# Clearing causal probabilities on GpSimd instead of masking scores on TensorE, and joining two projection phases, in a decoder layer

## The chip, the cores and the metric

One Trainium2 chip, one of its cores. The metric is the device time of one execution in microseconds (us). A core has TensorE (matmuls, PE in the profile, with its weight loads as PEld), VectorE (DVE), ScalarE (ACT), GpSimd (POOL) and SyncE (SP), which here only issues transfers.

## What is computed

A decoder layer over x of 4 sequences of 1024 tokens and 512 features, all in float32:

```python
x = x + causal_self_attention(layernorm(x))            # 16 heads of 32
x = x + cross_attention(layernorm(x), ctx) + b_o       # ctx: 4 x 2048 x 512
x = x + moe(x)                                         # 4 experts, the best 2 for a token

# in the self attention
scores = einsum('bhqd,bhkd->bhqk', q, k) * scale
scores = where(key > query, -inf, scores)
out = softmax(scores) @ v
# after it
x = x + out @ output_proj.T
Q = layernorm(x) @ W_q                                 # the queries of the cross attention
```

## The kernel before

The layer is a row of phases, each a block of its own in which every engine has a program in a fixed order, and all engines meet between two phases: `project` "qkv1" (layernorm, queries, keys, values), `attend` "self", `project_out` "out1" (output projection and residual), `project` "q2" (layernorm and queries of the cross attention), `project` "kv2" (its keys and values), `attend` "cross", `finish`, and `experts`. A projection splits both operands in a high and a low part (ScalarE writes the high one, VectorE the difference) and makes 12 matmuls of 512 columns for a tile of 128x512. The phases out1, q2 and kv2 each begin with a block of its own, `load_weights`: load the weights, turn them if need be, split them.

`attend` "self" handles four heads at a time. A round has 12 steps, and there are 16 rounds (4 passes of 4). A step is one block of 512 queries against one set of 128 keys. The first query block has the steps that are called A0 to A3 here, the second B0 to B7. A0 to A3 and B4 to B7 lie on the diagonal: there the queries begin at `first(e)`, so that these steps are 512, 384, 256 and 128 columns wide. The maximum of each row is found ahead from scores of their own (`score`, L708 and its mask L711, VectorE L881). For each step and head, `shift` (L720) makes the scores less their maximum with the keys on the partitions; on the diagonal a second matmul of 128 columns in bf16, identity by `mask_t`, adds -2^127 above the diagonal (L723). ScalarE takes the exponential into `probs` (L832), which has four buffers.

PE's order: in every step the shifts of four heads with scores between them; behind the second head of an even step `values` (L736) of the two steps before, and behind the second head of an odd step `sums` (L747) of the steps e-3 and e-2, of those only that PE sums itself. So the values of A0, A1 come in A2, of A2, A3 in B0, of B4, B5 in B6, and of B6, B7 in A0 of the next round. `sums` of A0 to A3, B3 and B7 are PE's. GpSimd sums the others into `partial` (L663 for B0 with B1, L665 for B2, B4, B5, B6), and `partial_sums` (L754) takes that over in the next round. GpSimd's order is by step too: `scale` (L671, the division by the sum) of a block that ended six steps ago, so at B1 and at B5, then the step's `add`. Each instruction of it waits until all four exponentials of its step are done.

In `project` "q2" VectorE makes the statistics (L258, L263, L266), GpSimd 1/sqrt (L243), VectorE the normalised tile (L273); PE turns it (L356), ScalarE and VectorE split it (L324, L279), PE multiplies (L373), and L336 and L290 take the result out in two parts. In `project_out` the split is L1002 and L1016, the matmuls L1048, the residual L1032.

Of the kernel before, what the change touches and what calls it, by code (L numbers as in the profile page):

```python
# [17 lines left out]
P = 128  # L18
# [117 lines left out]
def project(nc, name, src, chunks, norm, weights, outs, ident, neg_half):  # L136
# [6 lines left out]
    with ExitStack() as ctx:  # L143
        sb = lambda n, shape, dt=F32: ctx.enter_context(nc.sbuf_tensor(f"{name}_{n}", shape, dt))
        sig = lambda n, per, credit=0, step=1: Signal(nc, ctx, f"{name}_{n}", per, credit, step)
        w_hi = sb("w_hi", [P, len(weights), KT, D], F32R)
        w_lo = sb("w_lo", [P, len(weights), KT, D], F32R)
# [11 lines left out]
        load_weights(nc, f"{name}_w", weights, w_hi, w_lo, ident, first_loads)  # L159
# [45 lines left out]
        def _(sp):  # L205
# [22 lines left out]

            for s in range(4):
                stored[s].give_credit(sp)  # L230
# [155 lines left out]
def attend(nc, name, q_parts, k_parts, v, out_t, keys, causal, ident, ident_b, mask, mask_t, ones):  # L386
# [87 lines left out]

    adds = [e for e in pooled if steps[e][2] > 0]
# [58 lines left out]
    with ExitStack() as ctx:  # L534
# [33 lines left out]
        pv_done = sig("pv_done", NE, PB)  # L568
        pool_added = sig("pool_added", NADD, NADD)
# [74 lines left out]
        def _(pool):  # L644
# [21 lines left out]

# [17 lines left out]
        def _(pe):  # L684
# [239 lines left out]
def project_out(nc, name, attn_t, weight, bias, residual, out, ident):  # L924

    with ExitStack() as ctx:
        sb = lambda n, shape, dt=F32: ctx.enter_context(nc.sbuf_tensor(f"{name}_{n}", shape, dt))
        sig = lambda n, per, credit=0, step=1: Signal(nc, ctx, f"{name}_{n}", per, credit, step)
        w_hi = sb("w_hi", [P, 1, KT, D], F32R)
        w_lo = sb("w_lo", [P, 1, KT, D], F32R)  # L930
        a_in = sb("a_in", [P, 2, KT, CH])
        res = sb("res", [P, 2, TPC, D])
        a_loaded = [sig(f"a_loaded{u}", 1, step=16) for u in range(2)]
        res_loaded = [sig(f"res_loaded{u}", 1, step=16) for u in range(2)]
        attn_v = attn_t.rearrange("(b g) p t -> b p g t", g=HG)
        res_v = residual.rearrange("(c t p) d -> c p t d", p=P, t=TPC)


        def load_attention(sp, it, u):
            b, half = (it, u) if u < 2 else (it + 1, u - 2)  # L940
            sp.dma_start(a_in[:, half], attn_v[b, :, :, half * CH:(half + 1) * CH]).then_inc(a_loaded[half].sem, 16)

        def load_residual(sp, it, u):
            b, half = (it, u) if u < 2 else (it + 1, u - 2)
            sp.dma_start(res[:, half], res_v[b * 2 + half]).then_inc(res_loaded[half].sem, 16)

        def first_loads(sp):
            for u in range(2):
                load_attention(sp, 0, u)
                load_residual(sp, 0, u)  # L950

        load_weights(nc, f"{name}_w", [weight], w_hi, w_lo, ident, first_loads)
        a_hi = sb("a_hi", [P, 2, KT, CH], F32R)
        a_lo = sb("a_lo", [P, 2, KT, CH], F32R)
        row = sb("row", [P, D])
        y = sb("y", [P, 2, TPC, D])
        acc = [ctx.enter_context(nc.psum_tensor(f"{name}_acc{n}", [P, D], F32)) for n in range(4)]
        row_loaded = sig("row_loaded", 0)
        biased = sig("biased", 2)
        hi_ready = sig("a_hi_ready", 2)  # L960
        lo_ready = sig("a_lo_ready", 2, 2)
        acc_ready = sig("acc_ready", 8, 16)
        added = sig("added", 8, 16)
        stored = [sig(f"stored{u}", 1, 1, step=16) for u in range(2)]
        block = ctx.enter_context(nc.Block())

        def passes(eng, chunk):

            with eng.Fori(0, BATCH - 1) as it:
                for u in range(2):  # L970
                    chunk(it, u, True)
            for u in range(2):
                chunk(BATCH - 1, u, False)

        out_v = out.rearrange("(c t p) d -> c p t d", p=P, t=TPC)

        @block.sync
        def _(sp):
            for u in range(2):
                stored[u].give_credit(sp)  # L980
            if bias is not None:
                sp.dma_start(row[:, :], bias.rearrange("(o d) -> o d", o=1).to_broadcast([P, D])).then_inc(row_loaded.sem, 16)

            def chunk(it, u, more):
                if more:
                    sp.wait_ge(lo_ready.sem, lo_ready.at(it, u + 1))
                    load_attention(sp, it, u + 2)
                sp.wait_ge(added.sem, added.at(it, 4 * (u + 1)))
                sp.dma_start(out_v[it * 2 + u], y[:, u]).then_inc(stored[u].sem, 16)
                if more:  # L990
                    load_residual(sp, it, u + 2)

            passes(sp, chunk)
            for u in range(2):
                sp.wait_ge(stored[u].sem, stored[u].at(BATCH, 0))

        @block.scalar
        def _(act):
            def split_hi(it, u):
                act.wait_ge(a_loaded[u % 2].sem, a_loaded[u % 2].at(it, u // 2 + 1))  # L1000
                act.wait_ge(acc_ready.sem, acc_ready.at(it, 4 * (u - 1)))
                nc.scalar.activation(a_hi[:, u % 2], a_in[:, u % 2], ACT.Copy).then_inc(hi_ready.sem, 1)  # L1002

            split_hi(0, 0)
            passes(act, lambda it, u, more: split_hi(it, u + 1) if more or u == 0 else None)

        @block.vector
        def _(dve):
            lo_ready.give_credit(dve)
            added.give_credit(dve)  # L1010
            if bias is not None:
                dve.wait_ge(row_loaded.sem, 16)

            def split_lo(it, u):
                dve.wait_ge(hi_ready.sem, hi_ready.at(it, u + 1))
# [904 lines left out]
```

## Time and profile before

| what | value |
|---|---|
| median of 3 runs | 4449.33 us (4442.33 to 4449.73) |
| the profiled execution: time, span | 4446.99 us, 4445.3 us |
| PE, DVE, ACT, POOL busy | 4010.5, 2727.0, 2095.5, 2589.9 us |
| mean granted clock of TensorE | 0.94 |
| phase "self" (first score to last store) | about 341 to 1070 us |
| phases "out1", "q2" (first load to first load of the next) | 1071.7 to 1185.7, 1185.7 to 1334.3 us |
| start of "kv2" to its first matmul | 1334.3 to 1347.7 us |

A busy time is the sum over an engine's instructions. The granted clock is a share of full speed: 1 is 2.4 GHz and 0.5 is 1.2 GHz. The phases lie one behind the other, so a time won or lost in one is one of the whole.

### The profile page before, as it was taken

Reading aid. Unit: us, or ns where it says so; the run is one execution under the profiler, and the core shown is the slowest. Engines: PE = TensorE matmul, PEld = TensorE weight load, DVE = VectorE, ACT = ScalarE, POOL = GpSimd, SP = SyncE. Lnnn points to the kernel's source line nnn. Section 1 sums busy time; section 2 is a strip of 40 time slices with the busy share of each in tenths; the row PEclk is TensorE's granted clock in tenths of the full one; section 3 lists DMA queues with packets and bytes.
Section 4 is the critical chain, followed back from the end, with each engine's and each line's share of the span. In section 5 each row is a group of like instructions: output and inputs, shape, how many; then the busy total and the mean of one; then the engine's idle time right before and its main releaser. Section 6 shows DMA issues by size and latency. Waiting matters only on the chain. (4 is left out here: it accounts for less than half of the span.)

```text
span 4445.3 us, 60825 instructions
## 1 busy us (share of the span) xinstructions
PE 4010.5 (90%) x21522; PEld 2473.0 (56%) x21522; DVE 2727.0 (61%) x4963; ACT 2095.5 (47%) x3870; POOL 2589.9 (58%) x963
## 2 busy tenths in 40 slices
PE   6997999997788998999999999999999967349997
PEld 5874555554676886444444444444444445238885
DVE  4435777772453334877777777777777525336765
ACT  2112555553122111566666666666666634226665
POOL 0003455454000001699999999999999935618887
PEclk8996999998898998899999999999999978669998
DMA  4546454422555556122222222222222036434444
GB/s 145 179 156 145 107 113 90 107 48 87 206 193 180 174 171 170 34 58 58 58 58 58 58 58 58 58 58 58 58 58 58 6 144 137 76 105 81 80 83 62
DMA packets 275062, 432.66 MB, mean 97 GB/s; under 512 B 31689, under 2 KB 132041, under 8 KB 268618
## 3 DMA queue, kind: packets, MB, share of 16 engines
q1 hardware_dynamic: 251050, 390.23, 33.6%
q0 software_dynamic: 19776, 36.85, 4.9%
q8 instruction: 157, 2.57, 0.3%
q10 hardware_dynamic: 3968, 2.10, 0.2%
q14 instruction: 111, 0.91, 0.1%
HBM read 258.57 MB, written 170.52 MB: 97 GB/s over the span
## 5 line engine op out<-in xcount | busy, mean ns | idle before, releaser
L881 DVE TENSOR_REDUCE cross_neg_max<-cross_scores 128x1 f32<-128x512 f32 x2048 | 1264.8, 676 | 396.0 <-PE cross_scores L708 395.9
L665 POOL TENSOR_TENSOR cross_partial<-cross_partial,cross_probs 128x2048 f32<-128x2048 f32 x320 | 1465.6, 4580 | 66.7 <-ACT cross_probs L832 29.6
L832 ACT ACTIVATE cross_probs<-cross_shifted 128x512 f32<-128x512 f32 x2048 | 1074.1, 606 | 742.3 <-PE cross_shifted L720 707.6
L708 PE MATMUL cross_scores<-cross_k_stack,cross_q_stack 96*128 96x512 f32 x2048 | 875.9, 437 | 39.7 <-DVE cross_neg_max L881 27.4
L720 PE MATMUL cross_shifted<-cross_q_stack,cross_k_stack 98*128 98x512 f32 x2048 | 850.7, 420 | 13.9 <-ACT cross_probs L832 6.1
L720 PEld LDWEIGHTS cross_shifted<-cross_q_stack,cross_k_stack 98*128 98x128 f32 x2048 | 387.1, 190 | 385.5 <-issue 233.6
L708 PEld LDWEIGHTS cross_scores<-cross_k_stack,cross_q_stack 96*128 96x128 f32 x2048 | 395.2, 193 | 286.6 <-DVE cross_neg_max L881 224.1
L832 ACT ACTIVATE self_probs<-self_shifted 128x512 f32<-128x512 f32 (+3 forms) x768 | 358.8, 492 | 348.4 <-PE self_shifted L723 266.9
L881 DVE TENSOR_REDUCE self_neg_max<-self_scores 128x1 f32<-128x512 f32 (+3 forms) x768 | 388.0, 547 | 187.1 <-PE self_scores L708 96.2
L736 PE MATMUL cross_out<-cross_probs,cross_v 128*32 128x512 f32 x4096 | 492.7, 598 | 0.0
L708 PE MATMUL self_scores<-self_k_stack,self_q_stack 96*128 96x512 f32 (+3 forms) x768 | 308.3, 423 | 21.0 <-DMA self_k_stack<-k_hi 9.8
L720 PE MATMUL self_shifted<-self_q_stack,self_k_stack 98*128 98x512 f32 (+3 forms) x768 | 299.2, 408 | 11.8 <-issue 11.1
L665 POOL TENSOR_TENSOR self_partial<-self_partial,self_probs 128x2048 f32<-128x2048 f32 (+1 forms) x64 | 239.5, 3742 | 52.7 <-ACT self_probs L832 48.0
L647 POOL MEMSET cross_neg_max<- 128x128 f32 x1 | 0.2, 210 | 440.7 <-POOLq L1848 440.7
L736 PEld LDWEIGHTS cross_out<-cross_probs,cross_v 128*32 128x32 f32 x4096 | 106.7, 109 | 230.2 <-issue 178.0
L720 PEld LDWEIGHTS self_shifted<-self_q_stack,self_k_stack 98*128 98x128 f32 x768 | 151.1, 198 | 110.9 <-issue 77.9
L663 POOL TENSOR_TENSOR cross_partial<-cross_probs 128x2048 f32<-128x2048 f32 x32 | 146.6, 4580 | 111.7 <-ACT cross_probs L832 111.6
L708 PEld LDWEIGHTS self_scores<-self_k_stack,self_q_stack 96*128 96x128 f32 x768 | 159.4, 208 | 48.6 <-DVE self_neg_max L881 29.9
L901 DVE RECIPROCAL cross_inv<-cross_sum_sb 128x64 f32<-128x64 f32 x256 | 136.7, 538 | 67.5 <-ACT cross_sum_sb L818 67.5
L1228 POOL DMA_INDIRECT lists<-finish_pairs,finish_place x128 | 137.2, 1072 | 69.8 <-issue 43.3
L671 POOL TENSOR_TENSOR self_mixed<-self_out_sb,self_inv 128x512 f32<-128x512 f32 x32 | 40.9, 1278 | 228.9 <-issue 228.9
L1730 ACT ACTIVATE experts_t<-experts_t,experts_neg_mean,experts_rstd 128x512 f32<-128x512 f32 x140 | 106.5, 808 | 97.2 <-DVE experts_neg_mean L1807 86.1
(268 smaller groups left out, 6113.9 us busy)
## 6 DMA issues: line engine op xcount, KB each, us to landing
cross_k_stack<-k_hi SPq DMA_DIRECT2D x30, 1024.0 KB, 20.0
kv_x_in<-in_ctx SPq DMA_DIRECT2D x16, 1024.0 KB, 5.5
k_hi<-kv_out_hi SPq DMA_DIRECT2D x64, 256.0 KB, 2.6
k_lo<-kv_out_lo SPq DMA_DIRECT2D x64, 256.0 KB, 3.2
v<-kv_out_n SPq DMA_DIRECT2D x64, 256.0 KB, 2.3
cross_v<-v SPq DMA_DIRECT2D x32, 512.0 KB, 25.1
self_q_stack<-q_hi SPq DMA_DIRECT2D x30, 512.0 KB, 6.9
self_k_stack<-k_hi SPq DMA_DIRECT2D x30, 512.0 KB, 15.2
```

Of the source, the lines that this page charges most:

```text
L647: pool.memset(neg_max[:, :, :, :], 3.0e38).then_inc(filled.sem, 1)
L663: nc.gpsimd.tensor_tensor(total, probs[:, (e - 1) % PB, :, :], own, ALU.add).then_inc(pool_added.sem, 1)
L665: nc.gpsimd.tensor_tensor(total, total, own, ALU.add).then_inc(pool_added.sem, 1)
L671: nc.gpsimd.tensor_tensor(mixed[:, q % 2], out_sb[:, q % 2], inv[:, :], ALU.mult).then_inc(scaled.sem, 1)
L708: mm = nc.tensor.matmul(scores[at][:, 0:width], q_st[0:96, w, h, q0:q0 + P], k_st[0:96, w, h, half * WIDE:half * WIDE + width], start=True ...
L720: mm = nc.tensor.matmul(shifted[n % SHIFTED][:, f:], k_st[0:98, w, h, kt * P:(kt + 1) * P], q_st[0:98, w, h, qb * QB + f:(qb + 1) * QB], s ...
L736: mm = nc.tensor.matmul(out_ps[32 * h:32 * h + 32, f:], v_sb[:, w, kt, 32 * h:32 * h + 32], probs[:, e % NE % PB, h, f:], start=kt == 0, s ...
L832: nc.scalar.activation(probs[:, e % NE % PB, h, f:], shifted[n % SHIFTED][:, f:], ACT.Exp).then_inc(exped.sem, 1)
L881: nc.vector.tensor_reduce(neg_max[:, q % 2, column(a), half:half + 1], scores[n % (SLOTS * ROUNDS) % AHEAD][:, 0:width], AX.X, ALU.max, ne ...
L901: nc.vector.reciprocal(inv[:, cols], sum_sb[:, cols]).then_inc(inverted.sem, 1)
L1228: pool.indirect_dma_start(lists, bass.IndirectOffsetOnAxis(place[:, t, e:e + 1], 0), pairs[:, t, e, :], None).then_inc(listed, 16)
L1730: nc.scalar.activation(dst[:, t], dst[:, t], ACT.Identity, scale=rstd[:, n, t:t + 1], bias=neg_mean[:, n, t:t + 1]).then_inc(ready, 1)
```

## The change

In "self" the mask matmul on the shifted scores goes (L723, four for each diagonal step, 512 in all), so that the exponentials above the diagonal are no longer zero. A new instruction of GpSimd for each diagonal step, `clear`, sets them to zero in `probs`, on the 128 columns that begin at `first(e)`, for four heads at once. It waits for the step's exponentials. In GpSimd's order it stands behind that step's `scale` and ahead of its `add`. `values`, `sums` and `add` of a diagonal step now wait for its `clear`.

"out1" and "q2" become one phase, `bridge`. The output of the first stays in the chip as the input of the second, is stored as x1 nonetheless, and PE's order puts the output projection of chunk c+2 between the turns of chunk c, ahead of the queries of chunk c. The weights of the output projection are split in four pieces. The normalisation is ScalarE's. The high and low parts of the weights of "kv2" are made in the bridge as well, behind chunks 2 and 4, and kept, so that "kv2" begins with its own input loads and has no `load_weights`.

```diff
@@ attend
+    def cleared_until(e):
+        return sum(d <= e % NE for d in diagonals) + e // NE * len(diagonals)
...
             def add(it, e):
                 n, q = adds.index(e), qindex(e)
                 pool.wait_ge(exped.sem, exped.at(it, 4 * (e + 1)))
+                if on_diagonal(e):
+                    pool.wait_ge(cleared.sem, cleared.at(it, cleared_until(e)))
...
+            def clear(it, e):
+                pool.wait_ge(exped.sem, exped.at(it, 4 * (e + 1)))
+                block = probs[:, e % NE % PB, :, first(e):first(e) + P]
+                pool.affine_select(out=block, in_=block, compare_op=ALU.is_ge, fill=0.0, base=0,
+                                   pattern=[[0, 4], [1, P]], channel_multiplier=-1).then_inc(cleared.sem, 1)
...
                     if (e >= SCALE_LAG or not begins) and ends_block(e - SCALE_LAG):
                         scale(it, qindex(e - SCALE_LAG))
+                    if on_diagonal(e):
+                        clear(it, e)
                     if e in adds:
                         add(it, e)
...
-                                      q_st[0:98, w, h, qb * QB + f:(qb + 1) * QB], start=True, stop=not on_diagonal(e))
-                if on_diagonal(e):
-                    mm = nc.tensor.matmul(shifted[n % SHIFTED][:, f:f + P], ident_b[:, :], mask_t[:, :], start=False, stop=True)
+                                      q_st[0:98, w, h, qb * QB + f:(qb + 1) * QB], start=True, stop=True)
...
             def values(it, e):
                 pe.wait_ge(exped.sem, exped.at(it, 4 * (e + 1)))
+                if on_diagonal(e % NE):
+                    pe.wait_ge(cleared.sem, cleared.at(it, cleared_until(e)))
...
             def sums(it, e):
+                if on_diagonal(e % NE):
+                    pe.wait_ge(cleared.sem, cleared.at(it, cleared_until(e)))
@@ project
-        load_weights(nc, f"{name}_w", weights, w_hi, w_lo, ident, first_loads)
+        if not split:
+            load_weights(nc, f"{name}_w", weights, w_hi, w_lo, ident, first_loads)
@@ bridge, PE
+            pe.wait_ge(raw_loaded[0], 16)
+            for k in range(KT):
+                for m in range(KT):
+                    mm = nc.tensor.transpose(q_acc[k][:, m * P:(m + 1) * P], raw[:, 0, m, k * P:(k + 1) * P], ident[:, :])
+                mm.then_inc(w_turned, 1)
+            pe.wait_ge(ow_lo_ready, KT)
+            for t in range(2 * TPC):
+                project_tile(t // TPC, t % TPC)
+            for c in range(CHUNKS):
+                for t in range(TPC):
+                    turn_tile(c, t)
+                    if t and c + 2 < CHUNKS:
+                        project_tile(c + 2, t - 1)
+                if c + 2 < CHUNKS:
+                    project_tile(c + 2, TPC - 1)
+                pe.wait_ge(lo_ready, TPC * (c + 1))
+                if c == 0:
+                    pe.wait_ge(qw_lo_ready, 1)
+                for n in range(HG):
+                    queries(c, n)
@@ bridge, ACT
+            def attention_high(c):
+                act.wait_ge(a_loaded[c % 2], 16 * (c // 2 + 1))
+                after(act, acc_ready, TPC * c)
+                nc.scalar.activation(a_hi[:, :, :], a_in[:, c % 2], ACT.Copy).then_inc(a_hi_ready, 1)
...
+            for c in range(CHUNKS):
+                after(act, q_ready, HG * c)
+                for t in range(TPC):
+                    act.wait_ge(turned_ready, TPC * c + t + 1)
+                    nc.scalar.activation(xt_hi[:, :, t * P:(t + 1) * P], turned[t % 2][:, :, :], ACT.Copy).then_inc(hi_ready, 1)
+                if c + 1 < CHUNKS:
+                    normalise(c + 1)
+                if c + 3 < CHUNKS:
+                    attention_high(c + 3)
+                if c in (2, 4):
+                    next_high(c // 2 - 1)
+                for n in range(HG):
+                    act.wait_ge(q_ready, HG * c + n + 1)
+                    after(act, q_stored[n], 32 * c)
+                    nc.scalar.activation(out_hi[:, n], q_acc[n][:, :], ACT.Copy, scale=q_scale).then_inc(out_hi_ready, 1)
@@ bridge, DVE
+            for c in range(CHUNKS):
+                for t in range(TPC):
+                    dve.wait_ge(hi_ready, TPC * c + t + 1)
+                    nc.vector.tensor_tensor(xt_lo[:, :, t * P:(t + 1) * P], turned[t % 2][:, :, :],
+                                            xt_hi[:, :, t * P:(t + 1) * P].bitcast(F32), ALU.subtract).then_inc(lo_ready, 1)
+                    if t == 0 and c + 1 < CHUNKS:
+                        variance(c + 1)
+                    if t and c + 2 < CHUNKS:
+                        add_projection(c + 2, t - 1)
@@ bridge, SP
+            sp.dma_start(raw[:, 0], weight_rows(out_w)).then_inc(raw_loaded[0], 16)
+            load_attention(0)
+            load(0)
+            sp.dma_start(raw[:, 1], weight_rows(q_w)).then_inc(raw_loaded[1], 16)
...
+            for c in range(CHUNKS):
+                sp.wait_ge(added, TPC * (c + 1))
+                sp.dma_start(tiles_of(x1)[c], x_in[:, c % 3]).then_inc(x_stored[c % 3], 16)
+                if c + 3 < CHUNKS:
+                    load_attention(c + 3)
+                    load(c + 3)
```

## Rows read from the trace of the kernel before

**Rows 1.** Stretch, length, busy of PE, PEld, DVE, ACT, POOL, clock, DMA share, GB/s.
```profile
393.00:1055.00 662.00, 648.90 (x4870) 353.01 (x4873) 463.62 (x872) 385.31 (x830) 344.95 (x109) 0.99 0.38 85
1072.00:1182.00 110.00, 93.41 (x400) 77.06 (x400) 41.66 (x41) 17.09 (x9) 0.00 (x0) 0.91 0.67 231
1182.00:1334.00 152.00, 113.40 (x512) 90.44 (x512) 81.87 (x169) 37.90 (x65) 8.08 (x8) 0.87 0.51 178
```

**Rows 2.** GpSimd in time: start, us, line, out<-in, xcount, idle before and its releaser.
```profile
542.80 4.58 POOL L663 TENSOR_TENSOR self_partial<-self_probs 128x2048 f32<-128x2048 f32 x1 [0.81 <-ACT self_probs L832]
...
626.10 4.57 POOL L663 TENSOR_TENSOR self_partial<-self_probs 128x2048 f32<-128x2048 f32 x1 [0.82 <-ACT self_probs L832]
638.61 4.57 POOL L665 TENSOR_TENSOR self_partial<-self_partial,self_probs 128x2048 f32<-128x2048 f32 x1 [3.23 <-ACT self_probs L832]
...
644.36 6.00 POOL L665 TENSOR_TENSOR self_partial<-self_partial,self_probs 128x1536 f32<-128x1536 f32 x2
```

**Rows 3.** TensorE in order of time, the values of B4, B5 and of B6, B7.
```profile
642.46 1.71 PE L736 MATMUL self_out<-self_probs,self_v 128*32 128x512 f32 x16
...
647.39 0.23 PE L723 MATMUL self_shifted<-mask_t,ident_b 128*128 128x128 bf16 x1
647.43 0.36 PE L708 MATMUL self_scores<-self_k_stack,self_q_stack 96*128 96x256 f32 x1
...
647.79 0.86 PE L736 MATMUL self_out<-self_probs,self_v 128*32 128x256 f32 x16
```

**Rows 4.** TensorE in order of time, a masked score ahead of two unmasked matmuls.
```profile
624.91 0.47 PE L720 MATMUL self_shifted<-self_q_stack,self_k_stack 98*128 98x512 f32 x1
625.23 0.40 PE L708 MATMUL self_scores<-self_k_stack,self_q_stack 96*128 96x512 f32 x1
625.46 0.40 PE L720 MATMUL self_shifted<-self_q_stack,self_k_stack 98*128 98x512 f32 x1
```

**Rows 5.** ScalarE: an exponential of A1; TensorE: the values of A0, A1.
```profile
611.78 0.87 ACT L832 ACTIVATE self_probs<-self_shifted 128x384 f32<-128x384 f32 x2
...
613.07 1.71 PE L736 MATMUL self_out<-self_probs,self_v 128*32 128x512 f32 x16
```

**Rows 6.** GpSimd's groups by line and shape: busy us, mean ns, idle before.
```profile
L1232 POOL MEMSET finish_bias_lo<- 128x512 f32 x1 | 0.5, 534 | 0.0
L1251 POOL TENSOR_SCALAR_AFFINE_SELECT finish_earlier<-finish_earlier 128x64 f32<-128x64 f32 x1 | 0.4, 373 | 0.0
L65 POOL TENSOR_SCALAR_AFFINE_SELECT ident<-ident 128x128 f32<-128x128 f32 x1 | 0.3, 292 | 0.0
L56 POOL MEMSET ident<- 128x128 f32 x1 | 0.2, 205 | 0.3 <-POOLq L1911 0.3
```

**Rows 7.** Short waits of TensorE and the clock behind them, by stretch.
```profile
1242.00:1245.30 3.30, 3.15 (x10) 2.67 (x11) 2.68 (x6) 0.60 (x1) 0.00 (x0) 0.50 0.51 189
1245.30:1250.00 4.70, 4.70 (x24) 3.81 (x23) 1.29 (x2) 1.09 (x2) 0.00 (x0) 1.00 0.75 253
1024.50:1030.20 5.70, 5.70 (x24) 2.08 (x28) 0.63 (x1) 2.20 (x5) 0.00 (x0) 0.50 0.00 0
392.50:405.60 13.10, 13.10 (x51) 7.61 (x55) 6.01 (x11) 5.12 (x10) 0.00 (x0) 0.50 0.98 197
```

**Rows 8.** The wait of TensorE ahead of the first of these stretches, in order of time.
```profile
1242.15 1.11 PE L356 MATMUL q_turned<-ident,q_x_n 128*128 128x128 f32 x4 [2.34 <-DVE q_x_n L273]
```

**Rows 9.** The start of out1, and one tile of q2, in order of time.
```profile
1080.79 1.88 ACT L124 ACTIVATE out_w_hi<-out_w_turned 128x2048 fp32r<-128x2048 f32 x1 [17.02 <-PE out_w_turned L107]
...
1087.52 4.49 DVE L1016 TENSOR_TENSOR out_a_lo<-out_a_in,out_a_hi 128x2048 fp32r<-128x2048 f32 x2 [2.46 <-ACT out_a_hi L1002]
...
1219.56 0.60 PE L356 MATMUL q_turned<-ident,q_x_n 128*128 128x128 f32 x4
1219.91 1.17 PE L373 MATMUL q_acc<-q_xt_hi,q_w_hi 128*128 128x512 f32 x4
...
1222.80 0.60 PE L356 MATMUL q_turned<-ident,q_x_n 128*128 128x128 f32 x4
```

More of the change, by code:

```diff
@@ L133, in _, with project @@
                                         ALU.subtract).then_inc(lo_ready, 1)
-def project(nc, name, src, chunks, norm, weights, outs, ident, neg_half):
+def project(nc, name, src, chunks, norm, weights, outs, ident, neg_half, split=None):
     NOUT = 4 * len(weights)
@@ L227, in chunk @@
                         sp.dma_start(rows, out_n[:, s].rearrange("p (h d) -> p h d", h=HG)).then_inc(stored[s].sem, 16)
+            if split:
+                first_loads(sp)
             for s in range(4):
@@ L473, in attend @@
     NSUM = len(summed)
+    diagonals = [e for e in range(NE) if on_diagonal(e)]
+    NCLEAR = max(1, len(diagonals))
     adds = [e for e in pooled if steps[e][2] > 0]
@@ L921, in _, with bridge @@
             passes(dve, one_pass)
-def project_out(nc, name, attn_t, weight, bias, residual, out, ident):
+def bridge(nc, name, attn_t, out_w, residual, x1, q_w, q_out, q_scale, next_w, next_hi, next_lo, ident, neg_half):
+    CHUNKS = BATCH * SEQ // CH
     with ExitStack() as ctx:
         sb = lambda n, shape, dt=F32: ctx.enter_context(nc.sbuf_tensor(f"{name}_{n}", shape, dt))
-        sig = lambda n, per, credit=0, step=1: Signal(nc, ctx, f"{name}_{n}", per, credit, step)
-        w_hi = sb("w_hi", [P, 1, KT, D], F32R)
-        w_lo = sb("w_lo", [P, 1, KT, D], F32R)
-        a_in = sb("a_in", [P, 2, KT, CH])
-        res = sb("res", [P, 2, TPC, D])
-        a_loaded = [sig(f"a_loaded{u}", 1, step=16) for u in range(2)]
-        res_loaded = [sig(f"res_loaded{u}", 1, step=16) for u in range(2)]
-        attn_v = attn_t.rearrange("(b g) p t -> b p g t", g=HG)
[L936 to L975, printed above, removed]
@@ new lines, in bridge @@
+        stats = sb("stats", [P, TPC, 6])
+        mean_var = sb("mean_var", [P, TPC, 2])
+        var_eps = sb("var_eps", [P, TPC])
+        rstd = sb("rstd", [P, TPC])
+        shift = sb("shift", [P, TPC])
+        xt_hi = sb("xt_hi", [P, KT, CH], F32R)
+        xt_lo = sb("xt_lo", [P, KT, CH], F32R)
+        out_hi = sb("out_hi", [P, HG, CH], F32R)
+        out_lo = sb("out_lo", [P, HG, CH], F32R)
+        turned = [ctx.enter_context(nc.psum_tensor(f"{name}_turned{n}", [P, KT, P], F32)) for n in range(2)]
@@ new lines, in bridge @@
+        next_lo_ready = sem("next_lo_ready")
+        a_loaded = [sem(f"a_loaded{u}") for u in range(2)]
+        loaded = [sem(f"loaded{u}") for u in range(3)]
+        a_hi_ready = sem("a_hi_ready")
+        a_lo_ready = sem("a_lo_ready")
+        acc_ready = sem("acc_ready")
+        added = sem("added")
+        chain = sem("dve_chain")
+        var_ready = sem("var_ready")
+        rooted = sem("rooted")
+        scaled = sem("scaled")
+        normed = sem("normed")
+        turned_ready = sem("turned_ready")
@@ L977, in _, with after @@
+        weight_rows = lambda w: w.rearrange("(k p) n -> p k n", p=P)
+        def after(eng, semaphore, value):
+            if value > 0:
+                eng.wait_ge(semaphore, value)
         @block.sync
         def _(sp):
[L979 to L991, printed above, removed]
@@ L993, in _, with load_attention, load @@
-            passes(sp, chunk)
-            for u in range(2):
-                sp.wait_ge(stored[u].sem, stored[u].at(BATCH, 0))
+            def load_attention(c):
+                after(sp, a_lo_ready, c - 1)
+                sp.dma_start(a_in[:, c % 2], attn_v[c // 2, :, :, c % 2 * CH:(c % 2 + 1) * CH]).then_inc(a_loaded[c % 2], 16)
+            def load(c):
+                if c >= 3:
+                    sp.wait_ge(x_stored[c % 3], 16 * (c // 3))
+                    sp.wait_ge(normed, TPC * (c - 2))
+                sp.dma_start(x_in[:, c % 3], tiles_of(residual)[c]).then_inc(loaded[c % 3], 16)
@@ new lines, in turn_tile, with queries @@
+            def turn_tile(c, t):
+                pe.wait_ge(normed, TPC * c + t + 1)
+                after(pe, lo_ready, TPC * c + t - 1)
+                for k in range(KT):
+                    mm = nc.tensor.transpose(turned[t % 2][:, k, :], x_n[:, c % 2, t, k * P:(k + 1) * P], ident[:, :])
+                mm.then_inc(turned_ready, 1)
+            def queries(c, n):
+                after(pe, out_lo_ready, HG * (c - 1) + n + 1)
+                i = 0
+                for w, part in ((qw_hi, xt_hi), (qw_hi, xt_lo), (qw_lo, xt_hi)):
+                    for k in range(KT):
+                        mm = nc.tensor.matmul(q_acc[n][:, :], w[:, k, n * P:(n + 1) * P], part[:, k, :], start=i == 0, stop=i == 11)
+                        i += 1
+                mm.then_inc(q_ready, 1)
```

193 lines of the change are left out of this document (145 added, 48 removed).

## The prediction

> **What bounds it now.** I first read the busy time by stretch, to see where each part of the change lies [rows 1]. The self attention is TensorE's: 648.9 of 662 us busy at a clock of 0.99, with GpSimd busy for only 345. That share invites one to give GpSimd work. It is an average, so I went on to GpSimd in order of time [rows 2]: the reader is to see that its work is bunched. From the last exponential of B4 (where it starts at 638.61, 3.23 us idle before) it is busy without a break until 644.36 + 6.00 = 650.36, that is 11.8 us for add B4, scale, add B5, add B6. A round is (626.10 - 542.80) / 2 = 41.65 us. Then TensorE's values in order of time [rows 3]: those of B4, B5 start at 642.46, those of B6, B7 at 647.79, both while GpSimd still works off that bunch. That hurts nobody today, since values don't wait for GpSimd. Last I read the projections: "q2" has 113.4 us of TensorE work in 152 us [rows 1].
>
> **Self attention, what is saved.** A mask matmul takes 0.04 us to the next start (647.39 to 647.43) [rows 3], and it spoils the cover of the weight load that follows: a matmul of 512 columns right behind a mask holds TensorE for 0.32 us, one behind another matmul for 0.23 [rows 4]. So a mask costs at most 0.04 + 0.09 = 0.13 us, and at least its own 0.04. The wide ones are most, so I take 0.10. For 512 that is 51 us, if TensorE set the pace everywhere (20 to 67).
>
> **The price of a clear.** It is one affine select of 4 x 128 = 512 elements on 128 partitions. The trace has none of this size. One of 128 elements takes 0.29 us and one of 64 elements in three dimensions 0.37; a memset goes from 0.205 us at 128 to 0.534 at 512 [rows 6], 0.86 ns an element. With the memset's slope a clear is 0.29 + 384 x 0.86 ns = 0.62 us; with time in proportion to 128 elements it is 4 x 0.29 = 1.17. I take 0.95, above the middle, as the select of 64 shows that more dimensions cost something.
>
> **Where the clears stand.** Count from the last exponential of B4, 638.5. GpSimd's order becomes clear B4, add B4, scale, clear B5, add B5, clear B6, add B6, clear B7. Each instruction waits for the one before it, and such waits leave about 0.14 us. Clear B5 ends at 0.95 + 0.14 + 5.75 (add and scale, 638.61 to 644.36) + 0.95, with its semaphores about 8.0; the second half of TensorE's pair at 642.46 (values of B5, from 4.8, or 4.1 without the masks ahead of it) waits for it: 3.9 us idle. Behind that wait stand the last shifts of B6, so the exponentials of B6 and B7 are late as well, but still ready before GpSimd comes to them. Clear B7 ends at 11.8 + 4 x (0.95 + 0.14) = 16.2, and the values of B7 start at 16.35. Before they started at 9.5. TensorE is there at about 13 and idles 3.4 us.
>
> The rest of the round, from the values of B7 to the exponential of B4, is still TensorE's: 41.65 - 9.5 = 32.15 us. 18 of the 32 masks lie in it: less 1.8. Two clears find GpSimd idle, but no slack: the exponentials of A1 end at 611.78 + 0.49 = 612.3, the values of A0, A1 start at 613.07 [rows 5], 0.8 us later, and a clear with its hand-overs takes 1.1: 0.3 us, and the same for A3. So 32.15 - 1.8 + 0.6 = 30.95, and the round is 16.35 + 30.95 = 47.3, which is 5.65 us more. The other 14 masks lie where GpSimd sets the pace and give nothing. For 16 rounds: **+90 us**. Each 0.1 us in the price of a clear is 0.6 us a round (four in the bunch, two before A2 and B0). For 0.62 it is +3.7 a round (+59), for 1.17 +7.0 (+112).
>
> Of the Trainium skill, the GPSIMD Engine Reference, section "Engine selection", has it that GpSimd does an operation with one input at about the rate of the line, and one with two inputs some 2 times slower. The trace agrees as to the second: 4.57 us for 2048 elements is 2.2 ns an element, against the memset's 0.86. By that rule a clear is near the lower bound and the self attention 30 us better than in my sum.
>
> **The clock.** These idle times come back in another form. After a wait of 2.34 us [rows 8] the granted clock was 0.50 for 3.3 us, 10 matmuls in 3.3 us where the next 4.7 us have 24 [rows 7]; a like stretch of 5.7 us lies at 1024.5; and after the long wait before the first round it was 13.1 us with TensorE fully busy [rows 7]. Of a half-clock stretch nearly half is lost. The loss behind the first wait of a round is hidden by GpSimd's bunch; that behind the second isn't: 1.5 us for a stretch of 3.3, 2.8 for 5.7, 6 for 13. I take 2.4 us a round: **+38 us**, with 0 to 6 us a round as bounds.
>
> **The bridge.** Before, from the first load of "out1" to that of "kv2", 1334.3 - 1071.7 = 262.6 us. After, TensorE's work: a turn of a tile takes 0.35 us (1219.56 to 1219.91) and 12 matmuls 2.89 or less [rows 9], at best 12 x 0.227 = 2.72 as in the pace of 0.23 us a matmul [rows 4]. 64 groups of 12 at 2.76 and 32 turns are 188 us, 23.4 a chunk. Beside it the two phases have (41.7 + 81.9) / 8 = 15.4 us of VectorE a chunk and (17.1 + 37.9) / 8 = 6.9 of ScalarE [rows 1], of which the normalisation, 2 us, changes sides: both fit, and in the order written out their results are ready before TensorE asks. What isn't covered:
>
> - The head. The weights are turned by 1080.8 as before [rows 9]. In quarters their split ends at 1082.2, then 1.9 and 2.3 us for the first activation: first matmul at 1086.0, 14.3 us in. It was 1089.95, as two blocks met between.
> - `a_hi` has one buffer, so that chunk 1 waits for chunk 0's matmuls and then 1.9 + 2.3 us: 4.4. Chunk 2 the same, less the turns: 3.5.
> - Chunk 6 has no projections to put between its turns, and VectorE's statistics of chunk 7 (3.2 us) stand between the first splits: 4.3 us. Chunk 7: 3.
> - Half-clock stretches behind these: 8 in all.
> - The end, last matmul to next phase: 5.1 as before.
>
> Sum: 188 + 14.3 + 4.4 + 3.5 + 7.3 + 8 + 5.1 = 230.6, so **-32 us**. The x1 store and the loads of a chunk are 5 MB in 23.4 us, 214 GB/s, under the 231 that "out1" moved [rows 1], so I cost them at nothing; without that cover a chunk's loads would come late by a few us each (up to +15 in all). The splits of the weights of "kv2" (1.9 us ScalarE, 2.3 VectorE, twice) lie under the queries of chunks 2 and 4. "kv2" itself began its matmuls 13.4 us in, as its input was queued behind its weights; with its input first, and 5.5 us for a load of 1 MB, it starts about 6 us in: **-7 us**. Together -39, bounds -25 and -48.
>
> **Sum.** 4447.0 + 90 + 38 - 39 = 4536 for the profiled execution, which is 2.3 us below the median of the runs; so 4538 for the median.
>
> **Rivals.**
>
> - *The bunch, without the clock* (0.2). Speaks for it: the steady rounds stay at 0.99 though TensorE is idle for 2% of them [rows 1]. Against: that is in pieces far shorter than the 2.34 us that cost a stretch in "q2" [rows 8]. 4449 + 90 - 39 = 4500.
> - *The bunch, with a long half-clock stretch each round* (0.15). As before the first round, 13 us. Two waits of over 3 us in 12 us speak for it; against, that "q2" came back in 3.3. 6 us a round: 4449 + 90 + 96 - 39 = 4596.
> - *The clears are cheap* (0.05), which ends on the other side. The bridge wins 39 us, 2.4 us a round. If the clock holds, the rounds lose less than that from a clear of 0.95 - (5.65 - 2.4) / 6 = 0.41 us downwards. With 0.29 us, what 128 elements take, it is 1.7 a round: 4449 + 27 - 39 = 4437. Against it: no row makes 512 elements that cheap. Even clears of no cost leave the values of B5 behind add B4 and scale.
> - *The masks' whole saving shows* (0.02), if clears and adds did not queue: 4449 - 51 - 39 = 4359. GpSimd's order rules it out as I read it.
> - *By the skill's rule above* (within the forecast's chance): a clear of 0.62 and the clock as I take it, 4449 + 59 + 38 - 39 = 4507.
>
> The forecast itself has 0.58. Its own range is 4500 to 4570.
>
> **How the numbers follow.** Nearly all the chance is on the slower side. The range takes in the cheap clear without clock loss (4449 + 59 - 39 = 4469) and reaches to the long half-clock case with some of a dearer clear: 4465 to 4605. Below 0.2% (9 us) of difference a measurement of this kernel tells nothing; faster by more has the cheap clears and the whole saving less their edge, 0.05; the same 0.03; slower 0.92.
>
> **What would show it.** The round in the self attention: from one L663 to the next 47 to 50 us, not 41.65. Values waiting for the affine select in the waits of TensorE, some 7 to 8 us a round; GpSimd unbroken for 16 us; the mean of one clear, 0.62 to 1.17; the granted clock of the stretch below 0.95. The bridge about 231 us from its first load to that of "kv2", first matmul 14 us in. It would be wrong if the clear took under 0.45 us, if add B4 started later than clear B5 needs, or if TensorE had other work to do in those waits.

## The result

The changed kernel takes 4496.82 us (median of 4 runs, 4494.62 to 4503.84); the kernel before, on the same chip, takes 4445.93 (4 runs, 4442.33 to 4449.73). The ratio is 1.0117, with a 95% interval of 1.0100 to 1.0135: slower by 51 us. The forecast was 4538, so the loss was forecast at 89 us and is 51. The measured 4497 lies inside the whole range given, 4465 to 4605, and 3 us under the forecast's own, 4500 to 4570. The span of the profiled execution is 4496.7 us (before 4445.3), its granted clock 0.923 (before 0.94).

Where the 51.4 us of the two spans lie, by the first load of each phase: the self attention ends 87.1 us later (1158.8, before 1071.7). The bridge takes 237.3 us, to 1396.1 (the two phases took 262.6): 25.3 less. "kv2" makes its first matmul 5.4 us in, where it took 13.4: 8.0 less. All that follows is 2.4 less, which is within the spread of the runs.

### The profile page after: what moved, and what is told of

Read it like the earlier page. It is cut to its first block and busy times, and to the rows that moved or that the text cites. A ratio compares the mean times of both kernels' runs of the same rounds, so it can differ in the third digit from the quotient of the medians.

```text
span 4496.7 us, 59570 instructions
## 1 busy us (share of the span) xinstructions
PE 4045.4 (90%) x21010; PEld 2486.8 (55%) x21010; DVE 2716.0 (60%) x4942; ACT 2110.8 (47%) x3905; POOL 2667.9 (59%) x1091
## 3 DMA queue, kind: packets, MB, share of 16 engines
q1 hardware_dynamic: 246826, 381.84, 32.5%
## 5 line engine op out<-in xcount | busy, mean ns | idle before, releaser
L739 PEld LDWEIGHTS cross_shifted<-cross_q_stack,cross_k_stack 98*128 98x128 f32 x2048 | 388.2, 190 | 386.9 <-issue 237.1
L853 ACT ACTIVATE self_probs<-self_shifted 128x512 f32<-128x512 f32 (+3 forms) x768 | 349.7, 491 | 446.6 <-PE self_shifted L739 437.0
L739 PE MATMUL self_shifted<-self_q_stack,self_k_stack 98*128 98x512 f32 (+3 forms) x768 | 319.3, 446 | 13.9 <-issue 11.4
L681 POOL TENSOR_SCALAR_AFFINE_SELECT self_probs<-self_probs 128x512 f32<-128x512 f32 x128 | 81.3, 635 | 273.7 <-ACT self_probs L853 273.7
L739 PEld LDWEIGHTS self_shifted<-self_q_stack,self_k_stack 98*128 98x128 f32 x768 | 166.7, 227 | 133.6 <-issue 98.4
L755 PE MATMUL self_out<-self_probs,self_v 128*32 128x512 f32 (+3 forms) x1536 | 165.5, 540 | 59.2 <-POOL self_probs L681 59.2
L674 POOL TENSOR_TENSOR cross_partial<-cross_probs 128x2048 f32<-128x2048 f32 x32 | 146.5, 4579 | 115.1 <-ACT cross_probs L853 115.1
L727 PEld LDWEIGHTS self_scores<-self_k_stack,self_q_stack 96*128 96x128 f32 x768 | 175.0, 228 | 61.5 <-DVE self_neg_max L902 34.4
```

The source lines that it names most:

```text
L681: pool.affine_select(out=block, in_=block, compare_op=ALU.is_ge, fill=0.0, base=0, pattern=[[0, 4], [1, P]], channel_multiplier=-1).then_i ...
L727: mm = nc.tensor.matmul(scores[at][:, 0:width], q_st[0:96, w, h, q0:q0 + P], k_st[0:96, w, h, half * WIDE:half * WIDE + width], start=True ...
L739: mm = nc.tensor.matmul(shifted[n % SHIFTED][:, f:], k_st[0:98, w, h, kt * P:(kt + 1) * P], q_st[0:98, w, h, qb * QB + f:(qb + 1) * QB], s ...
L755: mm = nc.tensor.matmul(out_ps[32 * h:32 * h + 32, f:], v_sb[:, w, kt, 32 * h:32 * h + 32], probs[:, e % NE % PB, h, f:], start=kt == 0, s ...
L853: nc.scalar.activation(probs[:, e % NE % PB, h, f:], shifted[n % SHIFTED][:, f:], ACT.Exp).then_inc(exped.sem, 1)
```

## The profile after

The stretches of the self attention and of the bridge, in the columns of [rows 1], first:

```profile
393.00:1148.00 755.00, 681.27 (x4374) 365.12 (x4378) 464.79 (x872) 376.46 (x830) 429.29 (x239) 0.86 0.33 74
1158.00:1396.00 238.00, 205.58 (x912) 166.69 (x912) 114.97 (x191) 82.31 (x111) 8.08 (x8) 0.92 0.54 195
```

TensorE was idle for 13 us of 662 [rows 1] and is now for 74 of 755. Its clock fell from 0.99 to 0.86. GpSimd has 84 us more, nearly all of it the 128 clears. By GpSimd's busy share, 57%, nothing would seem wrong with it. So again its order of time, for one round, against [rows 2]:

```profile
654.05 4.58 POOL L674 TENSOR_TENSOR self_partial<-self_probs 128x2048 f32<-128x2048 f32 x1 [0.82 <-ACT self_probs L853]
...
666.39 0.64 POOL L681 TENSOR_SCALAR_AFFINE_SELECT self_probs<-self_probs 128x512 f32<-128x512 f32 x1 [3.06 <-ACT self_probs L853]
667.16 4.54 POOL L676 TENSOR_TENSOR self_partial<-self_partial,self_probs 128x2048 f32<-128x2048 f32 x1
671.66 1.26 POOL L688 TENSOR_TENSOR self_mixed<-self_out_sb,self_inv 128x512 f32<-128x512 f32 x1
672.87 0.63 POOL L681 TENSOR_SCALAR_AFFINE_SELECT self_probs<-self_probs 128x512 f32<-128x512 f32 x1
673.64 3.46 POOL L676 TENSOR_TENSOR self_partial<-self_partial,self_probs 128x1536 f32<-128x1536 f32 x1
677.05 0.64 POOL L681 TENSOR_SCALAR_AFFINE_SELECT self_probs<-self_probs 128x512 f32<-128x512 f32 x1
677.83 2.36 POOL L676 TENSOR_TENSOR self_partial<-self_partial,self_probs 128x1024 f32<-128x1024 f32 x1
680.14 0.63 POOL L681 TENSOR_SCALAR_AFFINE_SELECT self_probs<-self_probs 128x512 f32<-128x512 f32 x1
```

From the clear of B4 at 666.39 to the end of that of B7 at 680.77 GpSimd has no pause: 14.4 us, where it had 11.8. The clear of B5 ends at 673.50, since add B4 and the scale stand ahead of it. TensorE's values, in order of time, answer to [rows 3], then its waits in the stretch 393 to 1148 (total, times, longest), then the group of the clears (busy, mean ns, idle before):

```profile
669.52 1.06 PE L755 MATMUL self_out<-self_probs,self_v 128*32 128x512 f32 x8
...
673.65 0.85 PE L755 MATMUL self_out<-self_probs,self_v 128*32 128x384 f32 x8 [3.07 <-POOL self_probs L681]
...
679.55 1.08 PE L755 MATMUL self_out<-self_probs,self_v 128*32 128x256 f32 x8
...
680.92 0.66 PE L755 MATMUL self_out<-self_probs,self_v 128*32 128x128 f32 x8 [0.29 <-POOL self_probs L681]
```

```profile
PE self_out L755 <- POOL self_probs L681: 59.2, 26, 4.3
```

```profile
L681 POOL TENSOR_SCALAR_AFFINE_SELECT self_probs<-self_probs 128x512 f32<-128x512 f32 x128 | 81.3, 635 | 273.7 <-ACT self_probs L853 273.7
```

The values of B4 and B5 were one run of 16 matmuls and are now cut in two by a wait of 3.07 us, until 0.15 us after the clear of B5. Those of B7 start 0.15 us after its clear, but TensorE idled for only 0.29 us there. What it did in between is seen in the clock, by stretch:

```profile
671.00:674.00 3.00, 0.35 (x5) 0.19 (x8) 0.00 (x0) 0.00 (x0) 2.86 (x4) 1.00 0.07 26
674.00:687.00 13.00, 12.71 (x68) 7.35 (x60) 5.98 (x10) 5.46 (x13) 7.27 (x5) 0.52 0.39 87
687.00:700.00 13.00, 12.84 (x102) 7.06 (x102) 9.34 (x17) 7.56 (x18) 1.91 (x3) 0.95 1.04 213
```

In the 13 us behind the wait it is as busy as ever, at 0.52: 68 matmuls, where the next 13 us have 102. The stretch at half clock goes from 674.5 to 688.2, 13.7 us: it is over four times as long as the wait ahead of it. Each steady round has one such wait and one such stretch, of 10.2 or of 13.7 us. A round, from one L674 to the next, takes 46.3 to 48.5 us.

In the bridge, TensorE's waits, then in order of time SyncE's first load, the start of the matmuls behind the waits, SyncE's first load of "kv2" and TensorE's first turn there:

```profile
PE bridge_q_acc L1214 <- DMA bridge_raw<-in_L_attn_output_proj: 14.0, 1, 14.0
PE bridge_acc L1191 <- DVE bridge_a_lo L1116: 12.8, 3, 4.9
PE bridge_turned L1199 <- DVE bridge_xt_lo L1162: 5.4, 3, 3.0
```

```profile
1158.83 0.38 SPq L1026 DMA_DIRECT2D bridge_raw<-in_L_attn_output_proj  x1
...
1172.81 2.04 PE L1191 MATMUL bridge_acc<-bridge_ow_hi,bridge_a_hi 128*128 128x512 f32 x4 [4.90 <-DVE bridge_a_lo L1116]
...
1190.01 1.22 PE L1191 MATMUL bridge_acc<-bridge_ow_hi,bridge_a_hi 128*128 128x512 f32 x2 [4.39 <-DVE bridge_a_lo L1116]
...
1207.15 2.07 PE L1191 MATMUL bridge_acc<-bridge_ow_hi,bridge_a_hi 128*128 128x512 f32 x4 [3.52 <-DVE bridge_a_lo L1116]
...
1396.11 0.94 SPq L152 DMA_DIRECT2D kv_x_in<-in_ctx  x2
...
1401.53 1.76 PE L358 MATMUL kv_turned<-ident,kv_x_in 128*128 128x128 f32 x7 [10.65 <-DMA kv_x_in<-in_ctx]
```

The first matmul of the projection is 14.0 us in (1172.81 less 1158.83), and the two waits for the one buffer of `a_hi` and `a_lo` are 4.39 and 3.52 us.

## The experiments

All are edits of the changed kernel. "Before" is the kernel before in the same job; a round is a steady one of the self attention, measured between equal steps of two rounds.

**The two parts apart.** `bridge_only` has the masks back and no clears; `clears_only` has the three phases of before behind a self attention as changed.

```diff
-                                      ..., start=True, stop=True)
+                                      ..., start=True, stop=not on_diagonal(e))
+                if on_diagonal(e):
+                    mm = nc.tensor.matmul(shifted[n % SHIFTED][:, f:f + P], ident_b[:, :], mask_t[:, :], start=False, stop=True)
```

```diff
-            in_phase(nc, bridge, "bridge", attn1, ...
+        in_phase(nc, project_out, "out1", attn1, ...
+        in_phase(nc, project, "q2", x1, ...
```

> The bridge alone, the self attention as before. If the phases add up, as I hold, the trace after puts the bridge at 237.3 us against 262.6 and the start of kv2 at 5.4 against 13.4, so 33 us less than before: 4413. The self attention's round stays at 41.65 us. Rival, the parts interact: the bridge's gain belongs to the state in which the slowed self attention leaves the chip, then it is under half of that, 4430 or more.

Measured: 4405.8 us, before 4438.29, ratio 0.9927 (0.9910 to 0.9943): 32.5 faster. Round 41.66, bridge 236.9, "kv2" 5.5 in.

> The clears alone, projections as before. If the phases add up, the self attention is 87 us longer (its last store to the next phase's first load moved from 1071.7 to 1158.8): 4533, round 47.7 us on average.

Measured: 4525.93, before 4438.29, ratio 1.0197 (1.0180 to 1.0214): 87.6 slower. -32.5 and 87.6 make 55, and both together measured 51. Each of the three has an interval of 7 or 8 us on either side, so the parts add up within what can be seen. The whole loss is the clears'.

In `clears_only` the rounds are not alike, though each has the same instructions. Two of them:

```profile
481.80:527.10 45.30, 41.15 (x283) 22.43 (x282) 31.16 (x60) 23.66 (x54) 26.94 (x15) 0.92 0.43 95
573.20:621.50 48.30, 44.10 (x283) 23.97 (x282) 31.29 (x60) 23.82 (x54) 26.92 (x15) 0.86 0.40 89
```

The same 283 matmuls and the same 26.9 us of GpSimd take 45.3 us at a clock of 0.92 and 48.3 at 0.86. TensorE's idle time is 4.2 us in both, so the 3 us between them go with the clock.

**What the masks were worth.** `no_mask` has neither clears nor masks; the exponentials above the diagonal are left in.

```diff
-                    if on_diagonal(e):
-                        clear(it, e)
```

> With the bridge; neither mask matmuls on the shifted scores nor clears, so the self attention leaves out the causal mask on the probabilities. It prices the masks alone. By my term, 0.10 us a mask: 51 us less than the bridge alone, 4362, round 38.4 us. By the lower bound, only the mask's own 0.04 us: 4393, round 40.4. If the exponentials or the maxima set the pace once the masks are gone, above 4393.

Measured: 4379.93, before 4438.29, ratio 0.9866 (0.9849 to 0.9882). Against `bridge_only` that is 26 us, not 51. Round 39.5. TensorE's waits show a new one:

```profile
PE self_sum L767 <- POOL self_partial L674: 18.0, 16, 5.8
```

In a steady round it is 0.7 us. The phases behind the self attention take what they take in `bridge_only` (the bridge 237.1 against 236.9 us, all from "kv2" on 3093.8 against 3091.3), though the values that they work on differ. The partial sums (L754 before) want add B6. That add ended at 650.36 [rows 2]; the partial sums behind it, from the trace of before, TensorE in order of time:

```profile
651.41 1.04 PE L754 MATMUL self_sum<-self_partial,ones 128*32 128x512 f32 x8
```

That is a slack of one us. Take 2 to 3 us from TensorE's part of the round, and it arrives ahead of GpSimd. With the new wait added back, the masks gave about 2.9 us a round, 0.09 us each, or 46 us if all 16 rounds had it. Some 11 of these go into the wait, and most of the rest is lost outside the steady rounds: in this trace one round has a half-clock stretch and takes 41.3 us, the last round is 1.4 us longer than that of `bridge_only`, and the first add comes 2.6 us later.

**Whom a clear delays.** In `clear_aside` the clears write to a tile of their own, and nobody on TensorE waits for them; the masks are gone, so that the probabilities above the diagonal stay. GpSimd's order and work are those of the changed kernel. The exponential that uses the buffer again waits for the clear.

```diff
+        aside = sb("aside", [P, 4, P])
...
-                pool.affine_select(out=block, in_=block, ...
+                pool.affine_select(out=aside[:, :, :], in_=block, ...
...
-                if on_diagonal(e % NE):
-                    pe.wait_ge(cleared.sem, cleared.at(it, cleared_until(e)))
```

> As the changed kernel, but each clear writes to a tile of its own, and neither values nor sums nor adds wait for it, only the exponential that reuses the buffer; it leaves out the causal mask on the probabilities. GpSimd has the same work as after. Theory, the loss is TensorE's wait for the clears and the clock behind it: the time is that of the run without clears, 4362, within 5 us, and the clock of the self attention is 0.98 or more. Rival, GpSimd's additional 81 us themselves cost (late buffers for ScalarE, or memory traffic): 4450 to 4497.

Measured: 4446.98, before 4438.29, ratio 1.0021 (1.0012 to 1.0031), against `no_mask` 67 us more. Rounds of 43.2 to 46.1. TensorE's new wait, and ScalarE's for GpSimd:

```profile
PE self_sum L774 <- POOL self_partial L677: 51.2, 16, 7.7
```

```profile
ACT self_probs L852 <- POOL self_partial L677: 3.9, 13, 1.8
```

My theory that only the values' wait costs fell. The rival's two reasons fall as well: ScalarE waits for GpSimd only 3.9 us in all, and VectorE's instructions take as long with the clears as without them (464.79 us for 872 in the changed kernel, 463.62 for 872 before), so neither late buffers nor traffic show. With the values' wait gone, the partial sums wait instead, about 2.8 us in a steady round, and each round has half-clock stretches of 3.4 to 10 us again. Whoever takes the result of the bunch comes late; the values are only the first to notice.

**The clock.** `filled_waits` does all that the changed kernel does. Where TensorE would wait for the clears of B5 and B7 it first makes 12 and 8 matmuls that add zero to the values.

```diff
+                for _ in range({9: 3, 11: 2}.get(e % NS, 0) if causal else 0):
+                    for h in range(4):
+                        nc.tensor.matmul(out_ps[32 * h:32 * h + 32, :], nil[:, :], filler[:, :], start=False, stop=False, skip_group_check=True)
```

> The changed kernel with matmuls that add zeros to the output's accumulator: three groups of four of 512 columns ahead of the wait for the clear of B5, two ahead of that of B7, 2.5 and 1.7 us by the 0.85 us that such a group takes in the values. They only fill waits. Theory, the waits lower the clock and half-clock stretches of 10 to 14 us a round lose 2.3 us: the round falls from 47.7 to 45.4 us, the clock of the self attention rises from 0.87 to 0.97 or more, 37 us less than the changed kernel, about 4455. Rival, the clock isn't what costs, GpSimd's chain sets the whole round: no change within 5 us, or slower by the added matmuls.

Measured: 4457.6, before 4439.54, ratio 1.0040 (1.0026 to 1.0054). Its row for 393 to 1000, and its wait for the clears:

```profile
393.00:1000.00 607.00, 575.25 (x4272) 299.05 (x4272) 408.01 (x783) 314.53 (x696) 352.11 (x198) 0.99 0.41 91
```

```profile
PE self_out L764 <- POOL self_probs L687: 26.6, 46, 1.7
```

The rounds are alike, 44.9 us, and the clock is 0.99. By the difference of the ratios, 0.0077 of 4440 us, the kernel gains 34 us from work that computes nothing, give or take 10 by the two intervals. The traces say the same. The first load behind the self attention, in `filled_waits` and in `clears_only`, which has the changed kernel's self attention:

```profile
1125.70 0.38 SPq L1035 DMA_DIRECT2D bridge_raw<-in_L_attn_output_proj  x1
```

```profile
1164.87 0.39 SPq L92 DMA_DIRECT2D out_w_raw<-in_L_attn_output_proj  x1
```

That is 33 us ahead of the changed kernel's 1158.8, and 39 ahead of `clears_only`. The same self attention thus ended 87 us later than before in one trace and 93 in another; 5 of these 6 us lie ahead of the first add (416.2 and 421.4). The gain is the part of the loss that is the clock. What is left of the self attention's 87 us, 53 or 54, is the bunch.

**The order in GpSimd's queue.** `clear_first` puts a step's clear ahead of the scale.

```diff
+                    if on_diagonal(e):
+                        clear(it, e)
                     if (e >= SCALE_LAG or not begins) and ends_block(e - SCALE_LAG):
                         scale(it, qindex(e - SCALE_LAG))
-                    if on_diagonal(e):
-                        clear(it, e)
```

> The changed kernel with the clear ahead of the scale in GpSimd's order, so that the clear of B5 ends 1.3 us earlier and the clear of B7 ends as before. Theory, the chain to the clear of B7 and the clock set the round: the first wait falls from 3.07 to 1.8 us, the second grows; as some wait over 2 us stays, the clock still falls, and the time is the changed kernel's within 10 us. Rival, it is the wait for B5 alone that costs: 1.3 us a round and the half-clock stretch go, 40 us or more less.

Measured: 4496.17, before 4439.54, ratio 1.0125 (1.0108 to 1.0142), as the changed kernel. TensorE's values of B5 and of B7, in order of time:

```profile
677.35 0.85 PE L755 MATMUL self_out<-self_probs,self_v 128*32 128x384 f32 x8 [1.86 <-POOL self_probs L681]
...
685.67 0.66 PE L755 MATMUL self_out<-self_probs,self_v 128*32 128x128 f32 x8 [1.64 <-POOL self_probs L681]
```

The first wait is shorter by the scale, 1.2 us, and what it loses comes back as a second one, 1.64 us where 0.29 stood. TensorE is at half clock for 13.7 us in every round, as behind the wait of 3.07. The bunch is as long as it was (14.2 us from the clear of B4 to the end of that of B7, 14.4 in the changed kernel), and so is the round, 47.7 to 48.1 us.

**Ways out.** `hybrid` clears only A0 to A3, where GpSimd is idle, and masks B4 to B7. `adds_to_pe` clears all and gives B4, B5, B6 to TensorE's sums.

```diff
+    def by_clear(e):
+        return on_diagonal(e) and steps[e][1] == 0
```

```diff
-        return {4: (), 8: (0, 1, 2, 4, 5, 6), ...
+        return {4: (), 8: (0, 1, 2), ...
```

> The changed kernel, but only A0 to A3 are cleared by GpSimd, and B4 to B7 are masked by TensorE as before. GpSimd's bunch behind B4 is that of before. Theory: the bridge alone (4405.8 where before took 4438.3) less 16 masks of 0.09 us a round, 23 us: 4383, round 40.3 us, clock 0.98 or more. Rival, the clears of A1 and A3 cost all they save as the slack there is 0.8 us: 4400 to 4410.

> The changed kernel with all clears, but TensorE itself sums B4, B5 and B6, so that GpSimd's bunch is four clears and a scale. TensorE gets 0.85 + 0.6 + 0.45 = 1.9 us of sums a round and loses 2.9 us of masks. Theory, the adds in front of the clears were the loss: 1.0 us a round less than the bridge alone, 4390, round 40.7 us, no wait for a clear over 0.5 us, clock 0.98 or more. Rival, the clears cost by themselves wherever they stand: above 4406.

Measured: `hybrid` 4381.36, ratio 0.9870 (0.9853 to 0.9886), round 39.95; `adds_to_pe` 4386.02, ratio 0.9882 (0.9865 to 0.9898), round 40.76; before 4439.54. Their rows for 393 to 1000, `hybrid` first:

```profile
393.00:1000.00 607.00, 593.47 (x4432) 326.45 (x4432) 452.99 (x864) 359.15 (x785) 366.98 (x165) 0.99 0.41 92
```

```profile
393.00:1000.00 607.00, 592.38 (x4452) 320.00 (x4452) 450.10 (x864) 348.10 (x764) 246.63 (x174) 0.99 0.41 91
```

`hybrid` doesn't wait for a clear at all, and `adds_to_pe` once, for 0.7 us. In `adds_to_pe` all 128 clears are there, 0.637 us each, and its round is 1.2 us above that of `no_mask`, with the sums of B4, B5 and B6 on TensorE in the bargain: a clear is dear only behind the adds of the bunch. `hybrid` has GpSimd busier than `adds_to_pe` by 120 us in these 607, and its round is 0.8 us shorter; between the two whole times, 5 us, the intervals don't tell.

**The bridge.** `hybrid_bridge` is `hybrid` with two buffers of `a_hi` and `a_lo`, the split of chunk 2 earlier, and VectorE's statistics of chunk 7 behind chunk 6's splits; `hybrid_again` is `hybrid`, in the same job.

```diff
-        a_hi = sb("a_hi", [P, KT, CH], F32R)
+        a_hi = sb("a_hi", [P, 2, KT, CH], F32R)
...
-                after(act, acc_ready, TPC * c)
+                after(act, acc_ready, TPC * (c - 1))
...
-                    if t == 0 and c + 1 < CHUNKS:
+                    if t == (0 if c + 2 < CHUNKS else TPC - 1) and c + 1 < CHUNKS:
                         variance(c + 1)
```

> The hybrid (A0 to A3 cleared, B4 to B7 masked) with a second buffer for the two parts of the activation in the bridge, split one chunk earlier at the head, and the statistics of chunk 7 moved behind the splits of chunk 6. The waits of 4.4 and 3.5 us at the head go, of the 5.6 us in chunk 6 some 3 go, and with them three half-clock stretches of 3.4 to 6.8 us, 4 us: the bridge 226 us from its first load to that of kv2 where it was 237, and 10 us less than the hybrid. Rival, the loads aren't there earlier (the second chunk's activation landed 13.9 us after its issue), then half of it: 232 and 5 us.

> The hybrid once more, beside the one with the changed bridge on the same chip: ratio to before 0.987 as before, bridge 237 us.

Measured: 4364.81, ratio 0.9837 (0.9823 to 0.9850), and 4381.65, ratio 0.9880 (0.9865 to 0.9895); before 4438.5. The bridge takes 222.8 us instead of 236.8. TensorE's waits there:

```profile
PE bridge_acc L1197 <- DVE bridge_a_lo L1121: 4.9, 1, 4.9
...
PE bridge_turned L1205 <- DVE bridge_xt_lo L1168: 2.5, 2, 1.2
PE bridge_acc L1197 <- DVE bridge_x_in L1127: 2.4, 1, 2.4
```

The waits for `a_lo` go from 12.8 to 4.9 us, those at the turns from 5.4 (`hybrid_again`) to 2.5, and one of 2.4 is new: 8.4 us less waiting in these three, and 14.0 less time. The rest fits the half-clock stretches that stood behind the waits that went, though no run takes these apart. This is the fastest kernel of the study: 74 us under the kernel before and, by the ratios, 124 under the changed one.

## Why the prediction was right in its mechanism and off in its sizes

| term, us | predicted | measured |
|---|---|---|
| chain through GpSimd, clear at 0.95 us | +90 | +53 |
| (the same at the measured 0.635 us: less 0.315 x 6 x 16 = 30) | (+60) | |
| the clock behind the waits | +38 | +34 |
| bridge | -32 | -25.3 |
| start of "kv2" | -7 | -8.0 |
| the phases behind it | 0 | -2.4 |
| sum | +89 | +51 |

The measured 53 and 34 are the 87.1 of the trace, parted by `filled_waits`; each can be off by 10.

- **The price of a clear: the term that was mis-sized.** "I take 0.95, above the middle, as the select of 64 shows that more dimensions cost something." The 128 clears take 0.635 us. From the select of 128 elements [rows 6] to these 512 it is 0.345 us for 384 elements, 0.90 ns each, the memset's slope. What the select of 64 showed may have been a cost for each instruction, and I let it grow with the elements. That is 30 of the 38 us of error. The GPSIMD Engine Reference of the Trainium skill, section "Engine selection", has GpSimd at about line rate for one input. The trace now agrees: 0.90 ns for each further element beside the 2.2 of an add.
- **The place of the clears: right.** Counted from the last exponential of B4 (666.32), the values of B7 start at 14.6, and 16.35 was forecast; four clears at 0.315 less make 15.1. From there to the next round's B4 it is 33.9 us, where 30.95 and 2.4 of clock were forecast. The wait of the values of B5 is 3.07 us, forecast 3.9 with a clear of 0.95 (3.3 with one of 0.635).
- **The second wait: wrong in form.** 3.4 us idle ahead of the values of B7 were forecast, and 0.29 are there. At half clock TensorE fills that time with the same matmuls, slower. The values start by GpSimd either way. The sum took the start from GpSimd, so it cost nothing there.
- **The clock: the size right by luck, the stretch wrong.** I took stretches of 3.3 to 5.7 us behind one of two waits. They are 10.2 or 13.7 us in a steady round, behind one wait. Much of each lies where GpSimd sets the pace and costs nothing. Against the 44.9 us of `filled_waits` the rounds lose 1.4 to 3.6 us, 2.1 in the mean (34 / 16), where I had 2.4. Too short a stretch and too little cover cancelled out.
- **The masks: the price right, the premise not.** About 0.09 us each (0.10 taken). But the rival "the masks' whole saving shows" at 4359 doesn't come even without any clear: `no_mask` stands at 4380, and `before` beside it at 4438, where the prediction reckoned from 4449. The bunch was already near TensorE's path; I read the waits of before, saw none there, and didn't look how far off the next one was. It was 1 us.
- **The bridge: 6.7 us too good.** The head (14.0 for 14.3, or 14.7 as the prediction's own terms add up: 1082.2 + 1.9 + 2.3 = 1086.4) and both waits (4.39, 3.52 for 4.4, 3.5) came as worked out. A steady chunk takes 23.95 us, forecast 23.4, as the queries' matmuls follow each other at 0.232 to 0.235 us, not 0.227: 4.4 us in eight. Chunk 6 has 5.6 us of waits (4.3), chunk 7 2.65 (3). Half-clock stretches are some 20 us, a loss of 10 where 8 was taken.
- **"kv2": right**, 5.4 us in.
- **The rivals.** "The bunch, without the clock", at 4500, came nearer to the measured 4497 than the forecast, and by luck: it has the clock stay at 0.99, and it fell to 0.86. It is `filled_waits`, which had to make TensorE busy to get there, and that takes 4458. "A long half-clock stretch each round" came as to the length, 13.7 us, and not as to the loss of 6 a round. "By the skill's rule above", 4507, had the clear by the rule of the Trainium skill and the clock both near what they are, and the bridge too good by 7. With a clear of 0.635 the forecast's own sum would have been 4508, 11 us over.

What stays open: why some rounds of the same instructions have 6.8 or 10.2 us at half clock and others 13.7; why waits of 2.8 us in `clear_aside` bring 3.4 to 10.2 us at half clock and those of 1.86 and 1.64 in `clear_first` 13.7 each time; and how much of the last 14 us of `hybrid_bridge` is waits and how much is clock.

## What to carry to other kernels

Work for an engine that is half idle is free only where it is idle: read its order of time, find the unbroken bunch and who takes its result, and measure the slack there (1 us here) before putting anything into the bunch, even where nobody waits today. The clears made the self attention 87 us longer with four of eight inside the bunch, and 18 to 26 shorter once the adds or those four were taken out of it (the first load of the bridge at 1053.7 in `adds_to_pe` and 1046.1 in `hybrid`, 1071.7 before): move half of the work, or make room by moving an add away. Price a wait of TensorE by what the clock does behind it as well; here that was some 34 of 87 us.

## What the runs showed of the hardware

- Waits of 1.6 to 3.1 us, one or two in each round, were followed by 6.8 to 13.7 us at 1.2 GHz, mostly 10.2 or 13.7; behind that of 3.07 TensorE was busy for 12.71 of 13 us at 0.52. Without such waits (`filled_waits`, `hybrid`, `adds_to_pe`) the clock stayed at 0.99. I had expected 3.3 to 5.7 us, as behind the wait of 2.34 [rows 7, 8].
- Matmuls that compute nothing, put where TensorE would have waited, made the kernel faster by 34 us (24 to 44).
- An affine select of 4 x 128 elements in place on 128 partitions takes 0.635 us, with 0.14 us or less to the next instruction of GpSimd.
